# Graph layer of a four-layer kernel: the last product of seven normalised tiles goes from VectorE to ScalarE, in eight parts of 64 columns

## The chip, the cores and the metric

The kernel runs on one core of a Trainium2 chip. A core has TensorE (PE) for matrix products, VectorE (DVE), ScalarE (ACT) and GpSimd (POOL) for elementwise work, and SyncE (SP), which issues most of the transfers. The metric is device time in microseconds of one launch, as the median of several runs; lower is better.

## What is computed

Four graph layers stand in a chain over `x` of shape (8, 1024, 64): 8 graphs, 1024 nodes, 64 features. Ahead of every layer the rows are normalised and cut at zero. The third layer is the one touched here, together with the normalisation that follows it:

```python
def _L2_gnn_ref(x, t, net_params, A):
    weights = net_params.reshape(L, F, F)
    z = x.reshape(-1, A.shape[1], F)
    for i in range(L):                                 # L = 2
        h = jnp.einsum('mn,bnf->bmf', A, z)
        z = jnp.einsum('bmf,fg->bmg', h, weights[i])
        z = jax.nn.relu(z)
    return z
...
h = jnp.maximum(_layernorm(x, axis=-1), 0.0)
x = x + _L2_gnn_ref(h, 0, L2_gnn_net_params, adj)
h = jnp.maximum(_layernorm(x, axis=-1), 0.0)           # input of the last layer
x = x + _L3_gnn_ref(h, adj, L3_gnn_Wh, L3_gnn_bh, L3_gnn_W_out, L3_gnn_b_out)
```

`_layernorm` takes the mean from each row of 64 features and divides by the root of the variance plus 1e-5.

## The kernel before

The 1024 nodes lie in eight tiles of 128 partitions (`NT` = 8); one tile holds 512 columns, 8 graphs (`B`) of 64 features (`F`). Each layer is a block of its own: `hypergraph_layer`, `graph_attention_layer`, `graph_layer`, `last_attention`. Every engine has its own program in a block, written out by hand in the order in which it runs, and the engines wait for each other through counted semaphores. A block ends with a barrier of all engines (`fresh_semaphores`, L43), so nothing of the next block starts before the last instruction of this one.

The end of `graph_layer` is a loop over the eight tiles, on three engines:

- **TensorE.** `mix_second(t)` (L905) sums tile t over the graph: 16 matmuls of 128 x 512 into a bank of `ps_low`. It is followed by `count(t - 2)` (L913), two matmuls that count the rows that are not all zero, which wait for `lives` of that tile. After the last tile come `count(6)` and `count(7)`, then 16 small matmuls on `zero` (L939) and 16 on `counts` (L945).
- **VectorE.** For tile t it does `add_x(t)` (L1065: cut at zero and add to `x`, read from PSUM), `centre_tile(t)` (L1071 to L1073: mean, then `h = x - mean`), `spread_tile(t - 1)` (L1079, L1081: variance of the tile before), `find_lives(t)` (L1085, L1086) and `finish_tile(t - 1)`: a reciprocal of the root, `s` (L1091, 128 x 8), and one product over the whole tile, `h = max(h, 0) * s` (L1092, 128 x 512). After the loop: `spread_tile(7)`, `zero` (L1132), `sign` (L1133), `finish_tile(7)`, `marks` (L1136) and, when TensorE is through, `row_scale` (L1139), the last instruction of the block.
- **ScalarE.** `square_tile(t)` (L982: the squares of `h`) and then `root_tile(t - 1)` (L987); after the loop `root_tile(7)` and the copy of `counts` (L1015), for which L945 waits.

`Chain` (`link`) puts a wait for its own result behind a VectorE instruction: in `finish_tile` the product waits until the reciprocal has landed.

The normalised tiles in `m.h` are not read again in this block; the last layer reads them after the barrier.

Of the kernel before, what the change touches and what calls it, by code (L numbers as in the profile page):

```python
# [6 lines left out]
ACT = mybir.ActivationFunctionType  # L7
# [6 lines left out]
B, N, F = 8, 1024, 64  # L14
# [762 lines left out]
def graph_layer(nc, m, g):  # L777
# [4 lines left out]
    with ExitStack() as ctx:  # L782
        def sb(n, shape, dt=F32):
            return ctx.enter_context(nc.sbuf_tensor(f"gl_{n}", shape, dt))

        def sem(n):
            return nc.alloc_semaphore(f"gl_{n}")
# [7 lines left out]
        mean_t, var_t = sb("mean_t", [P, NT, B]), sb("var_t", [P, NT, B])  # L795
# [15 lines left out]
        summed, x_added = sem("summed"), sem("x_added")  # L811
        centred_t, squared_t, var_t_ready, std_t_ready = (
            sem("centred_t"), sem("squared_t"), sem("var_t_ready"), sem("std_t_ready"))
        lives_ready, flags_ready = sem("lives_ready"), sem("flags_ready")
        counted, counts_taken, counts_turned, marked = (
            sem("counted"), sem("counts_taken"), sem("counts_turned"), sem("marked"))
        block = ctx.enter_context(nc.Block())
# [1 line left out]
        def pair(q):  # L819
            return slice(2 * q, 2 * q + 2)  # L820
# [4 lines left out]
        def tiles(k):  # L825
            return slice(4 * k, 4 * k + 4)

        def project_bank(r):
            return m.ps_score[:, 1 - r, :].rearrange("p (t c) -> p t c", c=P)
# [4 lines left out]
        def second(part, q, k):  # L834
            return part[:, tiles(k), q * P:(q + 1) * P]

        @block.gpsimd
        def _(pool):
            for w in g.clear:
                pool.memset(w[:], 0.0).then_inc(cleared, 1)  # L840
# [108 lines left out]
        @block.scalar  # L949
        def _(act):  # L950
            def square(q):
                act.wait_ge(centred, q + 1)
                act.activation(sq[:, q % 2, :, :, :], m.h[:, :, pair(q), :], ACT.Square).then_inc(squared, 1)

            def root(q):
                act.wait_ge(var_ready, q + 1)
                act.activation(var[:, q, :, :], var[:, q, :, :], ACT.Sqrt).then_inc(std_ready, 1)

            def copy_turned(q):
                act.wait_ge(x_turned, q + 1)  # L960
                if q >= 2:
                    act.wait_ge(projected[0], 2 * (q - 1))
                act.copy(turned[:, q % 2, :], m.ps_score[:, 0, :]).then_inc(x_copied, 1)

            def round_first(q):
                if q >= 2:
                    act.wait_ge(mixed, 2 * (q - 1))
                for k in range(2):
                    act.wait_ge(projected[0], 2 * q + k + 1)
                    act.copy(first_hi[:, q % 2, tiles(k), :], project_bank(0)[:, tiles(k), :])\  # L970
                       .then_inc(rounded[0], 1)

            def round_second(q):
                for k in range(2):
                    act.wait_ge(projected[1], 2 * q + k + 1)
                    act.copy(second(second_hi, q, k), project_bank(1)[:, tiles(k), :]).then_inc(rounded[1], 1)

            def square_tile(t):
                act.wait_ge(centred_t, t + 1)
                if t >= 4:  # L980
                    act.wait_ge(var_t_ready, t - 3)
                act.activation(sq[:, t % 4 // 2, t % 2 * 4:t % 2 * 4 + 4, :, :].rearrange("p t b f -> p (t b f)"),  # L982
                               m.h[:, t, :, :].rearrange("p b f -> p (b f)"), ACT.Square).then_inc(squared_t, 1)

            def root_tile(t):
                act.wait_ge(var_t_ready, t + 1)
                act.activation(var_t[:, t, :], var_t[:, t, :], ACT.Sqrt).then_inc(std_t_ready, 1)  # L987

            square(0)
            root(0)  # L990
            square(1)
            copy_turned(0)
            round_first(0)
            root(1)
            square(2)
            copy_turned(1)
            root(2)
            round_first(1)
            square(3)
            copy_turned(2)  # L1000
            root(3)
            round_first(2)
            round_second(0)
            copy_turned(3)
            round_first(3)
            round_second(1)
            round_second(2)
            round_second(3)
            for t in range(NT):
                square_tile(t)  # L1010
                if t:
                    root_tile(t - 1)
            root_tile(NT - 1)
            act.wait_ge(counted, 1)
            act.copy(counts[:], m.ps_score[0:B, 0, :]).then_inc(counts_taken, 1)  # L1015

        @block.vector
        def _(dve):
# [43 lines left out]
            def add_x(t):  # L1062
                x = m.x[:, t, :, :].rearrange("p b f -> p (b f)")
                dve.wait_ge(summed, t + 1)
                dve.scalar_tensor_tensor(out=x, in0=m.ps_low[:, t % 4, :], scalar=0.0, in1=x,  # L1065
                                         op0=ALU.max, op1=ALU.add).then_inc(x_added, 1)
                dve.wait_ge(x_added, t + 1)

            def centre_tile(t):
                x, h, mu = m.x[:, t, :, :], m.h[:, t, :, :], mean_t[:, t, :]  # L1070
                link(dve.tensor_reduce(mu, x, AX, ALU.add))  # L1071
                link(dve.tensor_scalar(mu, mu, 1.0 / F, None, ALU.mult))
                dve.tensor_tensor(h, x, mu.unsqueeze(2).to_broadcast([P, B, F]), ALU.subtract)\  # L1073
                   .then_inc(centred_t, 1)

            def spread_tile(t):
                s = var_t[:, t, :]
                dve.wait_ge(squared_t, t + 1)
                link(dve.tensor_reduce(s, sq[:, t % 4 // 2, t % 2 * 4:t % 2 * 4 + 4, :, :]  # L1079
                                       .rearrange("p t b f -> p (t b) f"), AX, ALU.add))  # L1080
                dve.tensor_scalar(s, s, 1.0 / F, EPS, ALU.mult, ALU.add).then_inc(var_t_ready, 1)  # L1081

            def find_lives(t):
                dve.wait_ge(centred_t, t + 1)
                link(dve.tensor_reduce(top[:, t, :], m.h[:, t, :, :], AX, ALU.max))  # L1085
                dve.tensor_scalar(lives[:, t, :], top[:, t, :], 0.0, None, ALU.is_gt).then_inc(lives_ready, 1)  # L1086

            def finish_tile(t):
                s, h = var_t[:, t, :], m.h[:, t, :, :]
                dve.wait_ge(std_t_ready, t + 1)  # L1090
                link(dve.reciprocal(s, s))  # L1091
                dve.scalar_tensor_tensor(out=h, in0=h, scalar=0.0, in1=s.unsqueeze(2).to_broadcast([P, B, F]),  # L1092
                                         op0=ALU.max, op1=ALU.mult)
# [29 lines left out]
            for t in range(NT):  # L1123
                add_x(t)
                centre_tile(t)
                if t:
                    spread_tile(t - 1)
                find_lives(t)
                if t:
                    finish_tile(t - 1)  # L1130
            spread_tile(NT - 1)
            dve.tensor_scalar(zero[:], top[:], 0.0, None, ALU.is_le).then_inc(flags_ready, 1)  # L1132
            dve.tensor_scalar(sign[:], top[:], 0.0, -1.0, ALU.is_gt, ALU.mult).then_inc(flags_ready, 1)  # L1133
            finish_tile(NT - 1)
            dve.wait_ge(marked, 1)
            dve.tensor_scalar(m.marks[0:B, :], m.ps_score[0:B, 1, :], ZERO_COL, None, ALU.mult)  # L1136
# [1476 lines left out]
```

## Time and profile before

| | |
|---|---|
| median of 3 runs | 2303.24 us (2299.11, 2303.24, 2304.76) |
| profiled execution, its own time | 2298.83 us |
| its span | 2296.8 us |
| busy over the span: PE, DVE, ACT, POOL | 89%, 88%, 61%, 41% |
| loop over the tiles, first `add_x` to `zero` | 696.76 to 733.95 us |
| end of the block, `row_scale` | 741.32 us |
| first DMA issued by the last layer | 742.39 us |

The span is what the profiler saw from the first to the last instruction; the 2.0 us that are missing to the execution's own time lie around it. The loop takes 37 us of 2297. The rows below are from timelines: when an instruction began (us from the span's start), how long it took, its engine, its line, what it wrote and read, and in brackets how long the engine stood idle before it and what ended that.

### The profile page before, as it was taken

To read this page: it belongs to the slowest core of one execution; us is meant where nothing else is said; L and a number is where in the kernel's file an instruction comes from. 1 tells how busy PE (TensorE), PEld (TensorE's weight loads), DVE (VectorE), ACT (ScalarE), POOL (GpSimd) and SP (SyncE) were. 2 spreads that over 40 slices of the span, in tenths; PEclk is the share of its full clock that TensorE was granted. 3 is DMA by queue.
4 is the path that set the end of the run, shared out by engine and by line. 5 is a ranking of instruction groups with operands and counts; after the bars stand their busy time and mean duration, and the time that the engine had idled before them with its cause. 6 is when DMAs were issued, how large, how long until landed. Compare 5 with 4: busy or idle time off the path is not lost. (4 is left out here: it accounts for less than half of the span.)

```text
span 2296.8 us, 61374 instructions
## 1 busy us (share of the span) xinstructions
PE 2048.7 (89%) x26446; PEld 1352.5 (59%) x26446; DVE 2022.9 (88%) x2704; ACT 1406.3 (61%) x2186; POOL 950.3 (41%) x542
## 2 busy tenths in 40 slices
PE   5888867478688699999999999999999999998886
PEld 5654436345476466666666666666666666665555
DVE  7568857499657699999999999999999999999995
ACT  4422225499631467666777666776667676676774
POOL 2259972136400244444444344444444444432211
PEclk9999977578988799999999999999999999999998
DMA  3000000534200320021111211201210210123442
GB/s 127 1 0 0 0 1 1 93 65 67 38 2 11 92 53 30 29 57 39 41 42 33 53 34 39 53 25 39 52 43 30 57 30 30 34 58 65 71 66 47
DMA packets 176817, 94.72 MB, mean 41 GB/s; under 512 B 158552, under 2 KB 163864, under 8 KB 176432
## 3 DMA queue, kind: packets, MB, share of 16 engines
q1 hardware_dynamic: 176560, 90.94, 18.0%
q8 instruction: 204, 3.34, 0.6%
q14 instruction: 53, 0.43, 0.1%
HBM read 80.09 MB, written 10.83 MB: 40 GB/s over the span
## 5 line engine op out<-in xcount | busy, mean ns | idle before, releaser
L535 ACT ACTIVATE x_sb<-x_sb,hid_neg_max 128x1024 f32<-128x1024 f32 x576 | 661.6, 1154 | 289.6 <-DVE hid_neg_max L450 289.4
L459 DVE STREAM_TRANSPOSE hid_weights_t<-x_sb 128x1024 f32<-128x1024 f32 x576 | 709.2, 1231 | 1.6 <-ACT x_sb L535 1.2
L450 DVE CUSTOM_DVE_ANT_0 x_sb<-ps_score,adj_mask,row_scale 128x1024 f32<-128x1024 f32 x512 | 636.1, 1242 | 16.2 <-PE ps_score L318 15.0
L338 PE MATMUL ps_low<-hid_weights_t,hid_x_rep 32*64 32x256 f32 x18432 | 577.5, 384 | 11.1 <-ACT hid_share L565 10.7
L318 PE MATMUL ps_score<-hid_y_hi,hid_xs 128*128 128x512 f32 x1152 | 522.7, 454 | 33.0 <-DVE hid_neg_max L450 27.4
L338 PEld LDWEIGHTS ps_low<-hid_weights_t,hid_x_rep 32*64 32x64 f32 x18432 | 393.2, 132 | 169.4 <-issue 98.0
L318 PE MATMUL ps_score<-hid_y_lo,hid_xs 128*128 128x512 f32 x1152 | 457.1, 397 | 0.0
L645 POOL TENSOR_TENSOR hid_z<-hid_z,hid_inv_cols 128x1024 f32<-128x1024 f32 x64 | 194.1, 3032 | 554.6 <-ACT hid_z L543 554.6
L318 PEld LDWEIGHTS ps_score<-hid_y_hi,hid_xs 128*128 128x128 f32 x1152 | 217.6, 189 | 259.7 <-issue 155.2
L318 PEld LDWEIGHTS ps_score<-hid_y_lo,hid_xs 128*128 128x128 f32 x1152 | 218.9, 190 | 44.2 <-issue 15.0
L637 POOL TENSOR_TENSOR hid_y_wide<-hid_y_wide,hid_y_hi 128x1024 f32<-128x1024 f32 x64 | 153.5, 2398 | 192.0 <-ACT hid_y_wide L526 192.0
L639 POOL TENSOR_TENSOR hid_y_lo<-hid_y_wide,marks 128x1024 fp32r<-128x1024 f32 x64 | 152.9, 2389 | 5.0
L350 PE MATMUL ps_low<-hid_z,hid_wz 128*128 128x512 f32 x256 | 121.8, 598 | 4.4 <-DVE hid_xs L421 3.9
L535 ACT ACTIVATION_READ_ACCUMULATOR x_sb<-x_sb,hid_neg_max 128x1 f32 x576 | 112.1, 195 | 0.0
L543 ACT COPY hid_z<-ps_low 128x1024 f32<-128x1024 f32 x72 | 73.1, 1016 | 47.7 <-PE ps_low L338 47.7
L2157 POOL TENSOR_TENSOR h_sb<-h_sb,hyp_share 128x512 f32<-128x512 f32 x72 | 94.9, 1318 | 5.7
L519 ACT CAST hid_y_hi<-ps_low 128x1024 fp32r<-128x1024 f32 x72 | 73.1, 1015 | 29.0 <-PE ps_low L303 16.5
L1397 ACT ACTIVATE ps_score<-gat_e_wide,e 128x1024 f32<-128x1024 f32 x64 | 70.8, 1107 | 25.0 <-PE ps_score L1272 19.1
L578 ACT COPY hid_share<-ps_low 128x512 f32<-128x512 f32 x56 | 32.9, 588 | 81.9 <-PE ps_low L366 81.9
L656 POOL TENSOR_TENSOR h_sb<-h_sb,hid_share 128x512 f32<-128x512 f32 x56 | 74.5, 1330 | 17.2 <-ACT hid_share L578 17.2
L2139 ACT ACTIVATE hyp_blend_exp<-ps_score,hyp_minus_one 128x512 f32<-128x512 f32 x54 | 37.1, 688 | 71.3 <-PE ps_score L2120 71.3
L450 DVE CUSTOM_DVE_ANT_0 x_sb<-ps_score,hid_masks,hid_row_flag 128x1024 f32<-128x1024 f32 x64 | 79.3, 1239 | 0.0
(349 smaller groups left out, 3059.9 us busy)
## 6 DMA issues: line engine op xcount, KB each, us to landing
hid_inv_cols<-hid_inv_rows SPq DMA_DIRECT2D x64, 512.0 KB, 3.7
hid_x_rep<-hid_row_space SPq DMA_DIRECT2D x64, 256.0 KB, 5.7
gat_x_rep<-gat_row_space SPq DMA_DIRECT2D x32, 256.0 KB, 5.7
gat_e_wide<-gat_e_space SPq DMA_DIRECT2D x8, 512.0 KB, 6.4
marks<-hid_mark_rows SPq DMA_DIRECT2D x8, 512.0 KB, 5.0
x_sb<-in_x SPq DMA_DIRECT2D x4, 512.0 KB, 6.0
hyp_neighbours<-in_adj SPq DMA_DIRECT2D x4, 512.0 KB, 7.2
edge_adj_high<-in_adj SPq DMA_DIRECT2D x4, 512.0 KB, 8.9
```

What stands on the lines that cost most here:

```text
L318: ins = pe.matmul(m.ps_score[:, i % 2, half * HALF:(half + 1) * HALF], xs[:, batch_of(g) % 2, t * P:(t + 1) * P], y[g % 2][k][:, half * HA ...
L338: ins = pe.matmul(m.ps_low[c * F:(c + 1) * F, a, 0:NT * Q], x_rep[a * Q:(a + 1) * Q, batch_of(g) % 2, b, :], weights_t[a * Q:(a + 1) * Q, ...
L350: ins = pe.matmul(m.ps_low[:, half, :], wz[:, g % HEADS, :], z[:, half * HALF:(half + 1) * HALF], start=True, stop=True)
L450: dve.tensor_tensor_reduce(ring[:, i % RING, :], m.ps_score[:, i % 2, :], mask, scale, HUGE, ALU.add, ALU.min, neg_max[:, g % 2, t:t + 1]) ...
L459: dve.transpose(weights_t[:, g % 2, :, t, :], ring[:, i % RING, :].rearrange("p (b j) -> p b j", j=Q)).then_inc(tile_turned, 1)
L519: act.copy(y[g % 2][0][:], wide(y_banks(g))).then_inc(y_hi, 1)
L535: act.activation(ring[:, i % RING, :], ring[:, i % RING, :], ACT.Exp, scale=-1.0, bias=neg_max[:, g % 2, t:t + 1], accum_out=row_sum[:, g ...
L637: pool.tensor_tensor(y_wide[:], y_wide[:], y[g % 2][0][:], ALU.subtract).then_inc(y_lo, 1)
L639: pool.tensor_tensor(y[g % 2][1][:], y_wide[:], m.marks[:], ALU.add).then_inc(y_split, 1)
L645: pool.tensor_tensor(rows, rows, inv_cols[:].rearrange("p i t -> p t i"), ALU.mult)\
L656: pool.tensor_tensor(out, out, share[:].rearrange("p (t f) -> p t f", f=F), ALU.add)\
L2157: pool.tensor_tensor(rows[:, t, :], rows[:, t, :], s, ALU.add)\
```

## The change

VectorE no longer does the whole of `finish_tile(t - 1)` in the loop. A new `invert_tile(t - 1)` makes the reciprocal alone, without the wait for its own result, and raises a new semaphore `inv_t_ready`. ScalarE has a `finish_tile` of its own behind `root_tile(t - 1)`: it waits for that semaphore and then does the product as eight activations of 128 x 64, one for each graph, `Relu` with the reciprocal as a scale of one value per partition. Tile 7, the last, stays with VectorE as it was.

```diff
@@ graph_layer
+        lives_ready, flags_ready, inv_t_ready = sem("lives_ready"), sem("flags_ready"), sem("inv_t_ready")
...
@@ scalar
+            def finish_tile(t):
+                act.wait_ge(inv_t_ready, t + 1)
+                for b in range(B):
+                    act.activation(m.h[:, t, b, :], m.h[:, t, b, :], ACT.Relu, scale=var_t[:, t, b:b + 1])
...
                 square_tile(t)
                 if t:
                     root_tile(t - 1)
+                    finish_tile(t - 1)
             root_tile(NT - 1)
...
@@ vector
+            def invert_tile(t):
+                dve.wait_ge(std_t_ready, t + 1)
+                dve.reciprocal(var_t[:, t, :], var_t[:, t, :]).then_inc(inv_t_ready, 1)
...
                 find_lives(t)
                 if t:
-                    finish_tile(t - 1)
+                    invert_tile(t - 1)
             spread_tile(NT - 1)
```

The order of VectorE's program in the loop, before, from `add_x` of one tile to the product of the tile ahead of it:

```order
L1065 SCALAR_TENSOR_TENSOR x_sb<-ps_low,x_sb 128x512
L1071 TENSOR_REDUCE gl_mean_t<-x_sb 128x8
L1072 TENSOR_SCALAR gl_mean_t<-gl_mean_t 128x8
L1073 TENSOR_TENSOR h_sb<-x_sb,gl_mean_t 128x512
L1079 TENSOR_REDUCE gl_var_t<-gl_sq 128x8
L1081 TENSOR_SCALAR gl_var_t<-gl_var_t 128x8
L1085 TENSOR_REDUCE gl_top<-h_sb 128x8
L1086 TENSOR_SCALAR gl_lives<-gl_top 128x8
L1091 RECIPROCAL gl_var_t<-gl_var_t 128x8
L1092 SCALAR_TENSOR_TENSOR h_sb<-h_sb,gl_var_t 128x512
```

And now (the new lines push the numbers up, so that `add_x` is L1071), up to the next tile's `add_x`:

```order
L1071 SCALAR_TENSOR_TENSOR x_sb<-ps_low,x_sb 128x512
L1077 TENSOR_REDUCE gl_mean_t<-x_sb 128x8
L1078 TENSOR_SCALAR gl_mean_t<-gl_mean_t 128x8
L1079 TENSOR_TENSOR h_sb<-x_sb,gl_mean_t 128x512
L1085 TENSOR_REDUCE gl_var_t<-gl_sq 128x8
L1087 TENSOR_SCALAR gl_var_t<-gl_var_t 128x8
L1091 TENSOR_REDUCE gl_top<-h_sb 128x8
L1092 TENSOR_SCALAR gl_lives<-gl_top 128x8
L1096 RECIPROCAL gl_var_t<-gl_var_t 128x8
L1071 SCALAR_TENSOR_TENSOR x_sb<-ps_low,x_sb 128x512
```

The product over 128 x 512 has gone from VectorE's row; the reciprocal is followed at once by the next tile's `add_x`.

ScalarE's program at the end of the loop, before:

```order
L982 ACTIVATE gl_sq<-h_sb 128x512
L987 ACTIVATE gl_var_t<-gl_var_t 128x8
L982 ACTIVATE gl_sq<-h_sb 128x512
L987 ACTIVATE gl_var_t<-gl_var_t 128x8 x2
L1015 COPY gl_counts<-ps_score 8x1024
```

And now:

```order
L982 ACTIVATE gl_sq<-h_sb 128x512
L987 ACTIVATE gl_var_t<-gl_var_t 128x8
L992 ACTIVATE h_sb<-h_sb,gl_var_t 128x64 x8
L982 ACTIVATE gl_sq<-h_sb 128x512
L987 ACTIVATE gl_var_t<-gl_var_t 128x8
L992 ACTIVATE h_sb<-h_sb,gl_var_t 128x64 x8
L987 ACTIVATE gl_var_t<-gl_var_t 128x8
L1021 COPY gl_counts<-ps_score 8x1024
```

Eight small activations stand between the root of one tile and the square of the next but one, and, at the end, ahead of the last root and of the copy of `counts`. No load of a function table stands among them.

## Rows read from the trace of the kernel before

**Rows 1.** Timeline of VectorE: start, duration, engine, line, what, [idle before <-releaser]:

```profile
700.39 0.69 DVE L1065 SCALAR_TENSOR_TENSOR x_sb<-ps_low,x_sb 128x512 f32<-128x512 f32 x1 [0.36 <-PE ps_low L905]
...
723.79 0.68 DVE L1065 SCALAR_TENSOR_TENSOR x_sb<-ps_low,x_sb 128x512 f32<-128x512 f32 x1
...
725.43 0.69 DVE L1073 TENSOR_TENSOR h_sb<-x_sb,gl_mean_t 128x512 f32<-128x512 f32 x1
726.04 0.68 DVE L1079 TENSOR_REDUCE gl_var_t<-gl_sq 128x8 f32<-128x512 f32 x1
...
727.55 0.17 DVE L1086 TENSOR_SCALAR gl_lives<-gl_top 128x8 fp32r<-128x8 f32 x1
727.63 0.20 DVE L1091 RECIPROCAL gl_var_t<-gl_var_t 128x8 f32<-128x8 f32 x1
727.86 0.69 DVE L1092 SCALAR_TENSOR_TENSOR h_sb<-h_sb,gl_var_t 128x512 f32<-128x512 f32 x1
728.47 0.68 DVE L1065 SCALAR_TENSOR_TENSOR x_sb<-ps_low,x_sb 128x512 f32<-128x512 f32 x1
...
732.31 0.20 DVE L1091 RECIPROCAL gl_var_t<-gl_var_t 128x8 f32<-128x8 f32 x1
...
733.15 0.68 DVE L1079 TENSOR_REDUCE gl_var_t<-gl_sq 128x8 f32<-128x512 f32 x1
...
733.95 0.19 DVE L1132 TENSOR_SCALAR gl_zero<-gl_top 128x64 f32<-128x64 f32 x1
734.05 0.19 DVE L1133 TENSOR_SCALAR gl_sign<-gl_top 128x64 f32<-128x64 f32 x1
```

**Rows 2.** Timeline of TensorE, the same stretch:

```profile
690.25 2.02 PE L880 MATMUL ps_score<-gl_w,gl_bent 128*128 128x128 f32 x16 [1.45 <-issue]
...
699.97 0.39 PE L905 MATMUL ps_low<-gl_second_lo,adj_t_sb 128*128 128x512 f32 x1
...
720.05 0.39 PE L905 MATMUL ps_low<-gl_second_lo,adj_t_sb 128*128 128x512 f32 x1
...
724.18 0.39 PE L905 MATMUL ps_low<-gl_second_lo,adj_t_sb 128*128 128x512 f32 x1
724.40 0.63 PE L913 MATMUL ps_score<-adj_t_sb,gl_lives 128*8 128x512 f32 x2
727.78 0.64 PE L913 MATMUL ps_score<-adj_t_sb,gl_lives 128*8 128x512 f32 x2 [2.75 <-DVE gl_lives L1086]
732.46 1.02 PE L913 MATMUL ps_score<-adj_t_sb,gl_lives 128*8 128x512 f32 x2 [4.04 <-DVE gl_lives L1086]
734.19 3.58 PE L939 MATMUL ps_score<-ident,gl_zero 128*8 128x128 f32 x16 [0.71 <-DVE gl_zero L1132]
737.70 3.58 PE L945 MATMUL ps_low<-ident,gl_counts 8*128 8x8 f32 x16
```

**Rows 3.** Timeline of ScalarE, the last two tiles:

```profile
730.84 0.63 ACT L982 ACTIVATE gl_sq<-h_sb 128x512 f32<-128x512 f32 x1 [3.67 <-DVE h_sb L1073]
731.65 0.21 ACT L987 ACTIVATE gl_var_t<-gl_var_t 128x8 f32<-128x8 f32 x1 [0.17 <-DVE gl_var_t L1081]
...
734.19 0.98 ACT L1015 COPY gl_counts<-ps_score 8x1024 f32<-8x1024 f32 x1
```

**Rows 4.** Timeline of ScalarE in the last layer: 16 activations back to back, and what follows:

```profile
2125.24 0.31 ACT L563 ACTIVATE hid_hidden<-ps_low,hid_inv_high 128x64 f32<-128x64 f32 x1
...
2128.38 1.20 ACT L535 ACTIVATE x_sb<-x_sb,hid_neg_max 128x1024 f32<-128x1024 f32 x1
```

**Rows 5.** Groups of ScalarE by line and shape: busy us, mean ns:

```profile
L2134 ACT ACTIVATE hyp_beta<-hyp_beta 128x64 f32<-128x64 f32 x9 | 2.3, 258 | 16.4 <-DVE hyp_beta L2174 16.4
L535 ACT ACT_TABLE_LOAD x1 | 1.3, 1283 | 0.0
```

**Rows 6.** Stretch after `count(6)`: window, busy by engine, granted clock of TensorE, DMA:

```profile
729.00:729.50 0.50, 0.00 (x0) 0.00 (x0) 0.47 (x2) 0.00 (x0) 0.00 (x0) 0.50 0.00 0
```

**Rows 7.** Timeline of SyncE: the first transfer of the last layer:

```profile
742.39 0.29 SPq L230 DMA_DIRECT2D hid_mark_rows<-marks  x1
```

More of the change, by code:

```diff
@@ L813, in graph_layer @@
             sem("centred_t"), sem("squared_t"), sem("var_t_ready"), sem("std_t_ready"))
-        lives_ready, flags_ready = sem("lives_ready"), sem("flags_ready")
+        lives_ready, flags_ready, inv_t_ready = sem("lives_ready"), sem("flags_ready"), sem("inv_t_ready")
         counted, counts_taken, counts_turned, marked = (
```

## The prediction

> **What bounds the kernel now.** The change touches 37 us of a span of 2297, so the averages of the page (TensorE 89% busy, VectorE 88%) say nothing here; I went to the timelines of the three engines in the loop over the eight tiles. On VectorE the reader is to see that from tile 1 on no row carries an idle time: each `add_x` follows the work of the tile before at once, and two of them lie 728.47 - 723.79 = 4.68 us apart [rows 1]. From tile 1 (700.39) to tile 7 (728.47) that is six periods, 28.08 us, without a gap. On TensorE the last matmul of tile 6 begins at 720.05 and that of tile 7 at 724.18, a period of 4.13 us [rows 2]. So VectorE sets the pace and falls behind by 0.55 us for each tile: when it takes up tile 7, the sums of that tile have been there for almost 4 us. At the end TensorE waits: 2.75 us ahead of `count(6)` and 4.04 us ahead of `count(7)` [rows 2]. ScalarE is idle for 3.67 us ahead of the last square [rows 3]. Then a fixed tail runs: `zero` at 733.95 [rows 1] releases 16 matmuls at 734.19, and 16 more follow from 737.70 [rows 2], and `row_scale` behind them ends the block. The next layer's first transfer is issued at 742.39, after the barrier [rows 7], and everything in that layer starts from there. What counts is therefore the start of `zero`: whatever it moves, the rest of the kernel moves by.
>
> **The change, part by part.**
>
> *Removed from VectorE.* Seven products of 128 x 512. In its period the product takes 728.47 - 727.86 = 0.61 us, since the next instruction begins before its 0.69 us are over; and the wait of the product for the reciprocal goes too, which holds the engine for 727.86 - 727.63 = 0.23 us from the reciprocal's start [rows 1]. What stays is the reciprocal with nothing waiting for it. The trace has no reciprocal of this kind; the nearest pair is `zero` and `sign`, two short instructions 0.10 us apart [rows 1]. Its bounds are that 0.10 and the 0.23 of now. I take 0.10, as in that pair, too, nothing waits for the first. The new period is 727.63 - 723.79 + 0.10 = 3.94 us, a saving of 0.74.
>
> *What is late next.* By itself VectorE would take up tile 7 at 700.39 + 6 x 3.94 = 724.03. But the sums come at TensorE's pace. `add_x(1)` begins 0.42 us after the start of tile 1's last matmul (699.97 to 700.39), so tile 7 cannot begin before 724.18 + 0.42 = 724.60 [rows 1, 2]. That is the later one: from about tile 5 on, TensorE is the bound, and VectorE shows idle times of some 0.1 to 0.2 us ahead of `add_x`. Tile 7's `add_x` comes 728.47 - 724.60 = 3.87 us sooner. In the last round the saving of 0.74 comes once more: the reciprocal of tile 6 at 724.60 + 3.84 = 728.44, the variance of tile 7 0.10 later, and `zero` 733.95 - 733.15 = 0.80 behind that [rows 1], at 729.34 instead of 733.95. **The sum is 4.61 us.** Seven savings of 0.74 would be 5.18; the missing 0.57 is TensorE's pace. With 0.23 for the reciprocal the period is 4.07, tile 7 begins at 700.39 + 6 x 4.07 = 724.81, `zero` at 724.81 + 4.07 + 0.80 = 729.68, and the gain is 4.27.
>
> *Added to ScalarE.* Seven times eight activations of 128 x 64, with a scale per partition. The nearest rows are the last layer's: sixteen such activations, back to back from 2125.24 to 2128.38, 0.196 us apart, 0.31 us and a little more each [rows 4]. These read PSUM; the new ones read SBUF. A 128 x 64 activation from SBUF with a constant scale took 258 ns [rows 5]. I take 0.196 us each, 1.57 us for eight, and as an upper bound 0.31 each with no overlap, 2.48. The work lies in ScalarE's idle time, but it makes a ring: reciprocal of tile t - 1, its eight parts, square of t + 1, root of t, reciprocal of t. It costs 0.20 + 1.57 + 0.63 + 0.21 [rows 1, 3 and 4] and three hand-overs of about 0.05 each (`zero`'s end at 734.14 to TensorE's start at 734.19): 2.76 us, or 3.67 at the upper bound. Both are under the 4.13 us of a period, so this costs nothing. A part would have to take 0.37 us for the ring to reach TensorE's period, and 0.44 for the period of now.
>
> *Queued behind the new wait.* On ScalarE the eight parts of tile 6 now stand ahead of the root of tile 7 and of the copy of `counts`, for which the last 16 matmuls wait. The parts begin at 728.44 + 0.20 + 0.05 = 728.69 and end at 730.26 (731.17 at the upper bound); the root of 0.21 and the copy of 0.98 [rows 3] are over at some 731.5 (732.4). The first 16 matmuls of the tail start at 729.34 + 0.24 = 729.58 and take 3.51 until the next 16 can begin [rows 2], at 733.09. That covers it by 0.7 to 1.6 us. VectorE's own product of tile 7, behind that root, is over before `marks` can start. `count(7)` is closer than it was: it ended 0.71 us before the first 16, and will now end at about the moment at which they could start, which may cost some hundredths.
>
> *A rule that speaks against the change.* The trace's row for a short activation on SBUF is 258 ns for 64 columns [rows 5], against 0.63 us for 512 in one [rows 3]: splitting is dear. The Trainium skill, in "VectorE: DVE Perf Modes", section on the TRN2 errata, has it that operations on SBUF pay a fixed latency for each instruction, and advises tiles of 512 elements or more; "ScalarE: Activation LUTs", rules for kernel authors, gives relu and mul to VectorE. By the latter page's formula (186 ns + 0.833 ns per element, 93 ns more for a scale by pointer, 93 ns of overlap) one part would be 0.24 us and eight 1.9 us, an estimate from the page; the sum would be the same, since the ring stays under TensorE's period.
>
> **The rivals.**
>
> *The clock holds at the end.* In the trace TensorE's granted clock falls to half (the 1.2 of 1.2 and 2.4 GHz) at 729.0, some 0.6 us after `count(6)` ended [rows 2, 6], and the whole tail runs at that level: 16 matmuls of 128 x 128 take 3.58 us, where 16 of the same size took 2.02 us just ahead of the loop [rows 2]. After the change `count(6)` follows `count(5)` directly, and one idle time of some 3.0 us remains ahead of `count(7)` instead of 2.75 and 4.04. If the clock holds through it, both sets of 16 gain about 1.5 us, `zero` 4.6 as before: 7.7 us in all, 2303.2 - 7.7 = 2295.5. Against it: 2.75 us idle, two matmuls and 0.6 us idle were enough in this trace. The Trainium skill ("TensorE: Matmul & The Clock Gate", section on the clock gate) says that the watch on activity runs freely, so that the moment of a fall differs from run to run; that fits a chance, not a certainty.
>
> *ScalarE's ring becomes the bound, and the kernel slower.* From 4.68 us on the ring is worse than the period of now. The parts alone can't do it by the rows. But if `Relu` drove the table of `Sqrt` out, each tile would have two table loads of 1.28 us [rows 5] in the ring: 2.76 + 2.57 = 5.33 us. Seven reciprocals, the first at some 704.2 (700.39 + 3.84), the seventh six rings later at 736.2, then 0.90 to `zero` at 737.1: 3.2 us later than now, 2306.4. The decision lies at 4.68 - 2.76 = 1.9 us more of ScalarE per tile. Against it: the compiled order has no table load in the loop, and `Relu` runs in the last layer [rows 4] without one between it and another function.
>
> *The gain doesn't get through.* VectorE's time is saved, but the next layer starts no sooner in effect, because a transfer or code that it waits for comes no sooner: 2303. Against it: its first transfer is issued only behind the barrier [rows 7].
>
> **How the numbers follow.** The profiled execution has 2298.83 us of its own, 4.41 below the median of the three runs, 2303.24; against its own time the sum gives 2294.2, against the median 2298.6. I forecast on the median: 2298.6 us, 0.20% faster. A measurement of this kernel can tell about 0.3% (6.9 us) from no change, so the likeliest case counts as no change. Chances: the forecast 0.76, the clock that holds 0.16, nothing gets through 0.05, the ring 0.03. The gain lies between 4.3 and 7.7 us, that is 2295.5 to 2299.0; the runs of before spread by 5.65 us, so I add 3 us below and 4 above and come to 2292.5 to 2303. Faster by over 0.3%: 0.12 from the clock and 0.09 from the spread of the runs, 0.21. Slower by over 0.3%: 0.03, from the ring, and from the spread where nothing gets through. Within: 0.76.
>
> **What would show it.** Right: two `add_x` 3.9 to 4.15 us apart; short idle times ahead of the late ones, ended by TensorE; eight parts about 0.2 us apart, over before the next square can begin; `zero` 4.3 to 4.6 us earlier; the stretch from `zero` to `row_scale` 7.4 us as now (some 4.3 if the clock holds). Wrong: reciprocals that wait for a root, a table load among the parts, the second 16 matmuls waiting for `counts`, or a last layer that is longer by what the loop saved.

## The result and the profile after

The changed kernel takes 2296.09 us (median of 22 runs), the kernel before 2301.07 (22 runs): ratio 0.9976, interval 0.9969 to 0.9983. That is 5.5 us of 2301 (3.9 to 7.1), less than the 0.3% that the prediction counts as a change. The profiled execution has 2297.86 us of its own and a span of 2296.1, only 0.7 us less than that of before. A span says little here: the first `add_x` of the loop begins at 701.93 us, before at 696.76, and no instruction ahead of it was changed. In the eleven traces of this study (two of before, two of the change, seven variants) it lies anywhere from 696.8 to 702.1. So the loop is read from its own first `add_x`.

The timeline of VectorE in the changed kernel answers to [rows 1] (start, duration, engine, line, what, idle before and its releaser; `add_x` is L1071, `zero` L1142 and `row_scale` L1149 here):

```profile
701.93 0.69 DVE L1071 SCALAR_TENSOR_TENSOR x_sb<-ps_low,x_sb 128x512 f32<-128x512 f32 x1 [3.13 <-PE ps_low L905]
705.55 0.69 DVE L1071 SCALAR_TENSOR_TENSOR x_sb<-ps_low,x_sb 128x512 f32<-128x512 f32 x1 [0.36 <-PE ps_low L905]
...
709.40 0.19 DVE L1096 RECIPROCAL gl_var_t<-gl_var_t 128x8 f32<-128x8 f32 x1
709.52 0.64 DVE L1071 SCALAR_TENSOR_TENSOR x_sb<-ps_low,x_sb 128x512 f32<-128x512 f32 x1
...
713.42 0.64 DVE L1071 SCALAR_TENSOR_TENSOR x_sb<-ps_low,x_sb 128x512 f32<-128x512 f32 x1
...
725.37 0.20 DVE L1096 RECIPROCAL gl_var_t<-gl_var_t 128x8 f32<-128x8 f32 x1
725.64 0.69 DVE L1071 SCALAR_TENSOR_TENSOR x_sb<-ps_low,x_sb 128x512 f32<-128x512 f32 x1
...
729.77 0.69 DVE L1071 SCALAR_TENSOR_TENSOR x_sb<-ps_low,x_sb 128x512 f32<-128x512 f32 x1
...
733.62 0.20 DVE L1096 RECIPROCAL gl_var_t<-gl_var_t 128x8 f32<-128x8 f32 x1
...
734.48 0.19 DVE L1142 TENSOR_SCALAR gl_zero<-gl_top 128x64 f32<-128x64 f32 x1
...
740.04 0.22 DVE L1149 SCALAR_TENSOR_TENSOR row_scale<-ps_low,gl_sign 128x64 f32<-128x64 f32 x1 [0.67 <-PE ps_low L945]
```

Two paces stand in these rows. From 709.52 to 713.42 a tile takes 3.90 us, and `add_x` follows 0.12 us behind the reciprocal: VectorE is bound by itself. From 725.64 to 729.77 it takes 4.13, and `add_x` begins 0.27 us behind the reciprocal: now it waits for TensorE, though the wait is too short to be shown in brackets. From the first `add_x` to `zero` are 734.48 - 701.93 = 32.55 us; before it was 733.95 - 696.76 = 37.19 [rows 1 for `zero`, the table for the first `add_x`]. The loop gave 4.64 us.

The timeline of ScalarE, the last two tiles, answers to [rows 3]:

```profile
729.72 2.02 ACT L992 ACTIVATE h_sb<-h_sb,gl_var_t 128x64 f32<-128x64 f32 x8 [0.69 <-DVE gl_var_t L1096]
732.15 0.63 ACT L982 ACTIVATE gl_sq<-h_sb 128x512 f32<-128x512 f32 x1 [0.41 <-DVE h_sb L1079]
732.95 0.21 ACT L987 ACTIVATE gl_var_t<-gl_var_t 128x8 f32<-128x8 f32 x1 [0.17 <-DVE gl_var_t L1087]
733.85 2.02 ACT L992 ACTIVATE h_sb<-h_sb,gl_var_t 128x64 f32<-128x64 f32 x8 [0.69 <-DVE gl_var_t L1096]
735.77 0.19 ACT L987 ACTIVATE gl_var_t<-gl_var_t 128x8 f32<-128x8 f32 x1
735.87 0.98 ACT L1021 COPY gl_counts<-ps_score 8x1024 f32<-8x1024 f32 x1
```

The reader is to see the 0.41 us ahead of the square: the parts are over, and ScalarE waits for VectorE, not the other way round. And the last root (735.77) follows the parts at once: it was held up by them, as was the copy of `counts` behind it. That copy is over at 735.87 + 0.98 = 736.85, still 1.2 us ahead of the 16 matmuls that need it (738.06 below).

The tail, on TensorE, with the granted clock in two stretches of it (window, busy time of PE, PEld, DVE, ACT, POOL, then the clock, 1.00 being the full level), answers to [rows 2, 6]:

```profile
729.57 1.09 PE L913 MATMUL ps_score<-adj_t_sb,gl_lives 128*8 128x512 f32 x4
733.76 0.64 PE L913 MATMUL ps_score<-adj_t_sb,gl_lives 128*8 128x512 f32 x2 [3.11 <-DVE gl_lives L1092]
734.72 3.41 PE L939 MATMUL ps_score<-ident,gl_zero 128*8 128x128 f32 x16 [0.32 <-DVE gl_zero L1142]
738.06 1.95 PE L945 MATMUL ps_low<-ident,gl_counts 8*128 8x8 f32 x16
```

```profile
734.70:737.40 2.70, 2.68 (x13) 1.74 (x14) 0.96 (x3) 2.16 (x7) 0.00 (x0) 0.50 0.00 0
738.00:740.00 2.00, 2.00 (x18) 1.86 (x16) 1.21 (x1) 0.00 (x0) 0.00 (x0) 1.00 0.00 0
```

`count(6)` now follows `count(5)` at once (the row of four), and one idle time of 3.11 us is left. The first set of 16 still runs at half the clock, the second at the full one: 1.95 us instead of 3.58. From `zero` to `row_scale` it is 5.56 us, before 7.37; the last layer's first transfer is issued 6.70 us behind `zero` (741.18), before 8.44 [rows 7]. So the tail gave another 1.74 us that the sum did not have.

### The profile page after: what moved, and what is told of

Same layout as the page of the kernel before. It is cut to its first block and busy times, and to the rows that moved or that the text cites. A ratio compares the mean times of both kernels' runs of the same rounds, so it can differ in the third digit from the quotient of the medians.

```text
span 2296.1 us, 61423 instructions
## 1 busy us (share of the span) xinstructions
PE 2054.6 (89%) x26446; PEld 1358.7 (59%) x26446; DVE 2018.8 (88%) x2697; ACT 1421.0 (62%) x2242; POOL 950.5 (41%) x542
```

## The experiments

Where no ratio is given, a variant has a single execution, under the profiler: there only stretches of its trace are read, from its own first `add_x`, and not its whole time.

**Is the work on ScalarE free?** The parts are left out, and with them the product of tiles 0 to 6.

```diff
-            def finish_tile(t):
...
                 if t:
                     root_tile(t - 1)
-                    finish_tile(t - 1)
             root_tile(NT - 1)
```

> The changed kernel without ScalarE's parts: the product of tiles 0 to 6 is left out altogether, VectorE still makes the reciprocals. Theory (the parts lie wholly in ScalarE's idle time): first add_x to zero takes 32.5 us as in the changed kernel (32.55), periods of 3.91 and then 4.13 us. Rival (the parts hold VectorE up somewhere): it gets shorter by more than 0.2 us. In the tail the copy of counts comes about 1.9 us sooner, and nothing waits for it: zero to the first transfer of the last layer stays 6.7 to 8.5 us, as TensorE's clock has it.

VectorE's timeline without the parts, first `add_x` and `zero`:

```profile
698.23 0.69 DVE L1065 SCALAR_TENSOR_TENSOR x_sb<-ps_low,x_sb 128x512 f32<-128x512 f32 x1 [3.14 <-PE ps_low L905]
...
730.78 0.19 DVE L1136 TENSOR_SCALAR gl_zero<-gl_top 128x64 f32<-128x64 f32 x1
```

32.55 us, to the hundredth what the changed kernel takes. 56 activations cost the path nothing. The tail is 6.47 us, 0.23 shorter than the change's. The copy of `counts`, which now comes early (731.02), is not the reason, since in the changed kernel it was over 1.2 us before it was needed: here the granted clock falls within `count(7)`, at 730.3, and is full again at 733.8, and the two sets take 3.23 and 1.95 us.

**How near is ScalarE to being the bound?** The same work in more pieces: 16 and 32 activations for a tile (2 and 4 in place of `n`).

```diff
-                    act.activation(m.h[:, t, b, :], m.h[:, t, b, :], ACT.Relu, scale=var_t[:, t, b:b + 1])
+                    for c in range(n):
+                        cols = slice(c * F // n, (c + 1) * F // n)
+                        act.activation(m.h[:, t, b, cols], m.h[:, t, b, cols], ACT.Relu,
+                                       scale=var_t[:, t, b:b + 1])
```

> Each of the eight parts cut into two of 32 columns: 16 activations for a tile. Ring of ScalarE: with 0.24 us measured for 64 columns and about 0.21 for 32, 16 take 3.4 us, with reciprocal, square, root and hand-overs 4.45 us. Theory (the ring binds as soon as it is above TensorE's 4.13): periods of 4.4 to 4.5 us, reciprocals that wait for a root, first add_x to zero about 35.0 us (the changed kernel 32.55, before 37.19). Rival (ScalarE has room, only TensorE and VectorE set the pace): 32.6 us.

> Each of the eight parts cut into four of 16 columns: 32 activations for a tile, about 0.2 us each, 6.4 us; ring 7.4 us. Theory: periods of about 7.4 us, first add_x to zero some 52.7 us, and in the tail the second 16 matmuls wait about 3 us for counts, so the kernel is 15 to 20 us slower than before (ratio 1.007 to 1.009). Rival (no ring: the parts trail behind and only the last tiles' rest is paid): first add_x to zero below 40 us, ratio under 1.004.

VectorE's timeline with 16 parts:

```profile
700.34 0.69 DVE L1074 SCALAR_TENSOR_TENSOR x_sb<-ps_low,x_sb 128x512 f32<-128x512 f32 x1 [3.12 <-PE ps_low L905]
...
712.21 0.20 DVE L1099 RECIPROCAL gl_var_t<-gl_var_t 128x8 f32<-128x8 f32 x1 [0.40 <-ACT gl_var_t L987]
...
716.61 0.20 DVE L1099 RECIPROCAL gl_var_t<-gl_var_t 128x8 f32<-128x8 f32 x1 [0.39 <-ACT gl_var_t L987]
...
735.06 0.19 DVE L1145 TENSOR_SCALAR gl_zero<-gl_top 128x64 f32<-128x64 f32 x1
```

And VectorE, then TensorE, with 32:

```profile
711.84 0.20 DVE L1099 RECIPROCAL gl_var_t<-gl_var_t 128x8 f32<-128x8 f32 x1 [3.35 <-ACT gl_var_t L987]
...
719.19 0.20 DVE L1099 RECIPROCAL gl_var_t<-gl_var_t 128x8 f32<-128x8 f32 x1 [3.34 <-ACT gl_var_t L987]
...
749.44 0.18 DVE L1145 TENSOR_SCALAR gl_zero<-gl_top 128x64 f32<-128x64 f32 x1
```

```profile
756.30 3.44 PE L945 MATMUL ps_low<-ident,gl_counts 8*128 8x8 f32 x16 [3.07 <-ACT gl_counts L1024]
```

The ring shows itself as the reciprocal's wait for a root of ScalarE, a wait that the changed kernel does not have. With 16 parts the period is 716.61 - 712.21 = 4.40 us and the loop takes 34.72; with 32 the period is 7.35, the loop takes 52.42 (first `add_x` at 697.02), the second set of 16 waits 3.07 us for `counts`, and the kernel is slower than before: 2319.06 us against 2301.88, ratio 1.0080, interval 1.0062 to 1.0098. So the ring of the prediction's slower rival is real, and eight parts are short of it. The table loads that were to lengthen it in that rival stand nowhere in the loop of the changed kernel's trace.

**Is it TensorE that holds the late tiles?** Its counts are moved out of the loop, so that its period falls to that of the 16 matmuls alone (3.63 us in the trace).

```diff
                 mix_second(t)
-                if t >= 2:
-                    count(t - 2)
-            count(NT - 2)
+            for t in range(NT - 1):
+                count(t)
             count(NT - 1)
```

> The changed kernel with TensorE's counts of tiles 0 to 6 all moved behind the last mixing, so that its period falls from 4.13 to about 3.66 us. Theory (TensorE took 0.5 to 0.6 us of the saving from about tile 4 on): all VectorE periods are 3.91 us, first add_x to zero 3.62 + 6 x 3.91 + 3.96 + 0.75 = 31.8 us instead of 32.55, no idle time ahead of the late add_x. Rival (TensorE is not what holds the late add_x): 32.5 us as before this edit.

VectorE's timeline:

```profile
698.26 0.69 DVE L1070 SCALAR_TENSOR_TENSOR x_sb<-ps_low,x_sb 128x512 f32<-128x512 f32 x1 [3.14 <-PE ps_low L905]
...
721.48 0.64 DVE L1070 SCALAR_TENSOR_TENSOR x_sb<-ps_low,x_sb 128x512 f32<-128x512 f32 x1
...
725.39 0.64 DVE L1070 SCALAR_TENSOR_TENSOR x_sb<-ps_low,x_sb 128x512 f32<-128x512 f32 x1
...
730.04 0.19 DVE L1141 TENSOR_SCALAR gl_zero<-gl_top 128x64 f32<-128x64 f32 x1
```

The late period is 3.91 us like the early one, and the loop takes 31.78 us instead of 32.55: TensorE's pace had kept 0.77 us.

**Is the shorter tail a matter of chance?** Both kernels once more, unchanged.

> The kernel before, unchanged, a second look at its tail. Theory (the tail's length hangs on TensorE's clock and that on the long idle times ahead of the last counts): first add_x to zero 37.19 us again; clock at half from ahead of count(7) through both sets of 16, zero to the first transfer of the last layer 8.4 to 8.6 us. Rival (the tail's clock is a matter of chance, the same for both kernels): the clock rises within the tail and it takes 6.5 to 7 us.

> The changed kernel, unchanged, a second look at its tail. First add_x to zero 32.55 us again. Theory (one idle time of 3.1 us instead of two makes the clock fall later, so that it comes back within the tail): zero to the first transfer 6.5 to 7 us, second set of 16 at the full clock in about 2 us. Rival (chance): 8.4 us, second set in 3.6 us, as before.

TensorE in the second trace of before, then in that of the change:

```profile
736.27 1.02 PE L913 MATMUL ps_score<-adj_t_sb,gl_lives 128*8 128x512 f32 x2 [4.06 <-DVE gl_lives L1086]
738.00 3.58 PE L939 MATMUL ps_score<-ident,gl_zero 128*8 128x128 f32 x16 [0.71 <-DVE gl_zero L1132]
741.51 3.58 PE L945 MATMUL ps_low<-ident,gl_counts 8*128 8x8 f32 x16
```

```profile
732.25 0.64 PE L913 MATMUL ps_score<-adj_t_sb,gl_lives 128*8 128x512 f32 x2 [3.11 <-DVE gl_lives L1092]
733.20 3.42 PE L939 MATMUL ps_score<-ident,gl_zero 128*8 128x128 f32 x16 [0.32 <-DVE gl_zero L1142]
736.56 2.06 PE L945 MATMUL ps_low<-ident,gl_counts 8*128 8x8 f32 x16
```

Before: loop 37.20 us, `zero` (737.76) to the first transfer (746.20) 8.44 again. Change: loop 32.55 again, tail 732.96 to 739.79, 6.83. The two experiments that, like the change, have one idle time ahead of the last counts (3.10 us without the parts, 2.49 with the counts late) have tails of 6.47 and 6.83 us; with 16 parts, where idle times of 0.86 and 3.77 us stand there, it is 8.60 (735.06 to 743.66). So in the traces taken, two of each kernel, the shorter tail goes with the change. It does not follow from the idle times in a simple way, though: the last experiment below has 1.27 and 3.75 us of them, and a tail of 7.09 (732.85 to 739.94).

**Does the clock alone make the tail?** In the kernel before, TensorE's two idle times are filled with matmuls into a bank that nobody reads; nothing else is touched.

```diff
+            pe.wait_ge(x_added, NT - 3)
+            for i in range(10):
+                pe.matmul(m.ps_low[:, 0, :], m.adj_t[:, 0, 0:P], second_hi[:, 0, :], start=True, stop=True)
             count(NT - 2)
+            for i in range(15):
+                pe.matmul(m.ps_low[:, 0, :], m.adj_t[:, 0, 0:P], second_hi[:, 0, :], start=True, stop=True)
             count(NT - 1)
```

> The kernel before, with ten matmuls of 128 x 512 without use ahead of count(6) and fifteen ahead of count(7), in TensorE's two idle times; VectorE and ScalarE unchanged. Theory (the tail's length is set by the clock alone, and the clock by TensorE's idle times ahead of the counts): first add_x to zero 37.2 us as before, clock full through the tail, zero to the first transfer 5.3 to 5.6 us instead of 8.44, ratio to before about 0.9988. Rival (the tail got shorter after the change because VectorE or ScalarE was through earlier): zero to the first transfer stays at 8.4 us.

TensorE's timeline, and the granted clock over the two sets:

```profile
737.76 0.63 PE L913 MATMUL ps_score<-adj_t_sb,gl_lives 128*8 128x512 f32 x2 [0.63 <-DVE gl_lives L1091]
739.49 1.91 PE L944 MATMUL ps_score<-ident,gl_zero 128*8 128x128 f32 x16 [1.10 <-DVE gl_zero L1137]
741.34 1.95 PE L950 MATMUL ps_low<-ident,gl_counts 8*128 8x8 f32 x16
```

```profile
739.50:741.30 1.80, 1.80 (x16) 1.35 (x16) 0.93 (x3) 0.98 (x2) 0.00 (x0) 1.00 0.00 0
741.30:743.30 2.00, 1.98 (x17) 1.86 (x16) 1.22 (x1) 0.00 (x0) 0.00 (x0) 1.00 0.00 0
```

The loop takes 37.18 us as before (702.07 to 739.25), the tail 5.14 (739.25 to 744.39) instead of 8.44, and the kernel 2299.12 us against 2302.30, ratio 0.9984, interval 0.9974 to 0.9995. VectorE and ScalarE do the same work as before, so 25 useless matmuls make the kernel faster by the clock alone.

**Both together on the change.** Counts late, and ten useless matmuls ahead of `count(7)`.

```diff
                 mix_second(t)
-                if t >= 2:
-                    count(t - 2)
-            count(NT - 2)
+            for t in range(NT - 1):
+                count(t)
+            pe.wait_ge(x_added, NT - 3)
+            for i in range(10):
+                pe.matmul(m.ps_low[:, 0, :], m.adj_t[:, 0, 0:P], second_hi[:, 0, :], start=True, stop=True)
             count(NT - 1)
```

> The changed kernel with the counts of tiles 0 to 6 behind the last mixing, and ten matmuls of 128 x 512 without use into a free bank, which fill most of TensorE's idle time ahead of count(7). Theory (the clock falls because TensorE is idle there): first add_x to zero 31.8 us, the granted clock stays full through most of the tail, both sets of 16 take about 2 us each, zero to the first transfer about 5.3 us (before 8.44, changed 6.70); against the kernel before 5.4 + 3.1 = 8.5 us less, ratio 0.996 to 0.9965. Rival (the tail's small matmuls let the clock fall anyway): 6.7 us or more for the tail, ratio 0.997.

TensorE's timeline:

```profile
732.15 1.92 PE L941 MATMUL ps_score<-ident,gl_zero 128*8 128x128 f32 x16 [0.33 <-DVE gl_zero L1144]
734.34 1.95 PE L947 MATMUL ps_low<-ident,gl_counts 8*128 8x8 f32 x16 [0.28 <-ACT gl_counts L1023]
```

Loop 31.80 us (700.11 to 731.91), tail 5.55 (to 737.46): 37.35 us from the first `add_x` to the first transfer, where before takes 45.63. The ratio to before is 0.9963, interval 0.9950 to 0.9975 (2295.11 us against 2304.68). It beats the kernel before; against the change (0.9969 to 0.9983) the intervals overlap. The 0.28 us show what is late next: the copy of `counts`, which ScalarE's parts of tile 6 hold up.

**What of the saving was work, what was waiting?** In the kernel before, VectorE keeps the product but does it behind the next tile's `add_x`.

```diff
@@ add_x(t)
                                          op0=ALU.max, op1=ALU.add).then_inc(x_added, 1)
+                if t >= 2:
+                    finish_tile(t - 2)
...
+            def invert_tile(t):
+                dve.wait_ge(std_t_ready, t + 1)
+                dve.reciprocal(var_t[:, t, :], var_t[:, t, :]).then_inc(step, 1)
...
-                dve.wait_ge(std_t_ready, t + 1)
-                link(dve.reciprocal(s, s))
+                dve.wait_ge(step, inverted[t])
...
-                    finish_tile(t - 1)
+                    invert_tile(t - 1)
             spread_tile(NT - 1)
...
+            finish_tile(NT - 2)
+            invert_tile(NT - 1)
             finish_tile(NT - 1)
```

> The kernel before, where VectorE keeps the product of each tile but does it one step later, behind the next tile's add_x, so that neither the product waits for the reciprocal nor the mean for add_x. Theory (of the saving of 0.77 us per tile 0.61 to 0.64 was the product's own work and 0.13 the wait for the reciprocal): period 4.45 us from tile 2 on, first add_x to zero about 35.0 us (before 37.19, changed kernel 32.55); of the 2.2 us 0.6 come from the product of tile 6, which moves behind zero. Rival (the waits cost nothing, the product's work is all): period 4.6 us or more, zero at 35.9 or later.

VectorE's timeline:

```profile
698.21 0.69 DVE L1065 SCALAR_TENSOR_TENSOR x_sb<-ps_low,x_sb 128x512 f32<-128x512 f32 x1 [3.14 <-PE ps_low L905]
...
710.07 0.20 DVE L1094 RECIPROCAL gl_var_t<-gl_var_t 128x8 f32<-128x8 f32 x1
710.18 0.64 DVE L1065 SCALAR_TENSOR_TENSOR x_sb<-ps_low,x_sb 128x512 f32<-128x512 f32 x1
710.74 0.68 DVE L1101 SCALAR_TENSOR_TENSOR h_sb<-h_sb,gl_var_t 128x512 f32<-128x512 f32 x1
711.33 0.68 DVE L1073 TENSOR_REDUCE gl_mean_t<-x_sb 128x8 f32<-128x512 f32 x1
...
714.56 0.64 DVE L1065 SCALAR_TENSOR_TENSOR x_sb<-ps_low,x_sb 128x512 f32<-128x512 f32 x1
...
732.85 0.19 DVE L1141 TENSOR_SCALAR gl_zero<-gl_top 128x64 f32<-128x64 f32 x1
...
733.05 0.69 DVE L1101 SCALAR_TENSOR_TENSOR h_sb<-h_sb,gl_var_t 128x512 f32<-128x512 f32 x1
```

The period is 714.56 - 710.18 = 4.38 us (expected 4.45), the loop 34.64 (expected 35.0). Without moving a single operation to another engine, the stretch gets 2.55 us shorter, of the 4.64 that the change gives. Some 0.6 of these 2.55 are not saved but moved: the product of tile 6 now stands behind `zero` (733.05). The other 1.95 or so are waits of VectorE that are now filled. They are two for each tile: that of the product for the reciprocal (the reciprocal is followed 0.11 us later by `add_x`), and that of the mean for `add_x`, for which the product now uses the time (the mean begins 711.33 - 710.18 = 1.15 us behind `add_x`, only some 0.5 later than without a product between them, although the product takes 0.59).

## Why the prediction was right, and where it missed

**VectorE's period.** Predicted 3.94 us, measured 3.90 to 3.97 while it is bound by itself. The reciprocal with nothing waiting for it takes 0.11 to 0.12 us to the next instruction; the choice of the low bound, 0.10, held. Of the 0.77 us saved per tile (4.68 to 3.91) 0.61 is the product, 0.12 the wait for the reciprocal (0.23 to 0.11), and the 0.04 that are left are the shorter `add_x` (0.68 to 0.64). The last experiment saves 0.30 (4.68 to 4.38) with the product still on VectorE, but not by the same waits alone: it also fills the mean's wait for `add_x`, which the change leaves as it is.

**TensorE as the next bound.** Predicted: tile 7's `add_x` 27.84 us behind the first (724.60 - 696.76), with TensorE in front from about tile 5 on. Measured: 729.77 - 701.93 = 27.84, with the 4.13 us pace in the last three periods; and with the counts moved away it was 0.77 us less. `zero`: 4.61 us predicted, 4.64 and 4.65 measured. Both parts of that sum were put too low, seven savings at 5.18 us (5.41 measured, 37.19 - 31.78) and TensorE's pace at 0.57 (0.77 measured). That they cancel is no luck: once TensorE sets the start of tile 7, a shorter period of VectorE no longer moves it.

**A term that was mis-sized on ScalarE.** The prediction took 0.196 us for a part, from activations that read PSUM. The parts that read SBUF follow each other every 0.24 us (733.85 to 735.77 for eight). The Trainium skill's "ScalarE: Activation LUTs", section on what a table load costs, gives 186 ns and 0.833 ns per element, 93 ns more for a scale by pointer and 93 ns of overlap, which makes 0.239 us; the trace agrees. It changed nothing in the sum because ScalarE had room to spare, 0.19 to 0.41 us ahead of each square; the ring at that price is about 3.1 us by the prediction's other terms. The two experiments with more parts put the ring's price on record: 4.40 us with 16, 7.35 with 32, each 0.05 beside what was expected. ScalarE's parts take 3.42 and 6.36 us of these (from the first part to the square), so all else in the ring takes some 0.98, and with 1.92 for eight parts the ring is an estimated 2.9 us.

**The step that failed: the tail at half the clock.** The prediction let both sets of 16 run as before, with 7.4 us from `zero` to `row_scale`, and gave a full clock through the whole tail as a rival. Neither came. The clock fell only about when `zero` came, the first set ran at half, and it was back for the second: 5.56 us, 1.8 less. It was not weighed that a fall that comes later can also leave room for the return. The repeat shows the same, with the fall 0.4 us behind `zero` (733.4) and the full clock again at 736.8, and the filled kernel before shows that the clock alone can make such a difference. What the change did to TensorE is to take away one of its two idle times, since VectorE is no longer late with `lives` of tile 6; that the later fall comes from this is the reading that the fillings support, not a thing measured by itself.

**The sum of both** is 45.63 to 39.25 us from the first `add_x` to the last layer's first transfer, 6.4 us (6.3 in the second traces), above the 5.5 of the ratio but inside its interval of 3.9 to 7.1. So is the 4.61 of the prediction: that its 0.20% came so near the measured 0.24% does not speak for the tail, whose miss only the rows show. The last layer, from its first transfer to the end of the span, takes 1554.4 and 1554.2 us before, 1554.9 and 1554.8 after; in the seven variants, whose last layer is the same, 1553.7 to 1556.2. Whether that half microsecond belongs to the change stays open.

**Rivals.** The clock that holds: it did so through the idle time of 3.11 us and fell all the same, so the full clock came for one set of two. The ring as a bound: not at eight parts, shown at 16 and 32. Nothing gets through: refuted, since the first transfer moved with `zero`. What the prediction named as a sign, idle times of VectorE ended by TensorE, was not to be found in brackets; it had to be read from the gap between the reciprocal and `add_x`.

## What to carry to other kernels

When one engine sets the pace of a loop by a small margin, what an edit gives is bounded by the next engine's period: compute that first, tile by tile, and take the later of the two starts. Moving work to an engine with idle time was free here because the ring it closes (hand-over, moved work, what is queued behind it, back) is shorter than the period, and because the copy queued behind it at the end still came in time; many small pieces lengthen exactly that ring, and with 32 of them that copy was 3.07 us late. And the tail behind a loop has a price of its own: ask what TensorE was doing just ahead of it.

## What the runs showed that was not expected

TensorE's clock made a tail of 32 small matmuls last 7.1, 5.3 or 3.8 us: at half throughout, half and then full, and full throughout. In the kernel before, the clock fell at 729.0, ahead of `count(7)`, and 7.1 us of matmuls back to back did not bring it back: it was full again only at 746.0, in the last layer. In the change it fell at about 734.4 and was full again at 738.0. The Trainium skill ("TensorE: Matmul & The Clock Gate", section on the clock gate) has it that idle time halves the clock and sustained work restores it. The fall agrees with both traces, a return within the tail only with that of the change; what decides over the return was not settled. Filling the idle time with useless matmuls took 3.3 us off the tail of the kernel before.
